# Four moves in the order of a gated cross-attention and expert layer: router, scaling, turn of the maxima, group loads

**Profile.** One profiled execution on the slowest core, in us unless ns is written; L12 is line 12 of the kernel. 1 busy time (PEld: TensorE's weight loads), 2 busy tenths in 40 slices (PEclk: granted clock), 3 DMA queues, 4 the chain that ended last, 5 costly groups with the idle time before them and its releaser, 6 DMA issues.

```text
span 456.6 us, 8400 instructions
## 1 busy us (share of the span) xinstructions
PE 434.2 (95%) x2294; PEld 224.6 (49%) x2294; DVE 313.4 (69%) x719; ACT 268.1 (59%) x564; POOL 223.1 (49%) x345
## 2 busy tenths in 40 slices
PE   8999989999998898999989999999999999999997
PEld 8663443333333333333544465765555555555745
DVE  1884967999998988989345777655655665631674
ACT  1644459999999988999644312034667676631110
POOL 5344536777787777777642677711233233232000
PEclk9999999999999999999988999999999999999999
DMA  8779654334444444343825452322332333312921
GB/s 257 249 202 279 225 181 145 84 84 101 108 108 94 105 96 99 96 99 103 260 71 160 144 204 95 122 88 59 87 89 81 88 90 83 92 48 63 379 98 48
DMA packets 45501, 58.93 MB, mean 129 GB/s; under 512 B 12496, under 2 KB 25680, under 8 KB 45456
## 3 DMA queue, kind: packets, MB, share of 16 engines
q1 hardware_dynamic: 38864, 46.05, 35.9%
q0 software_dynamic: 4960, 10.53, 7.0%
q10 hardware_dynamic: 1632, 1.84, 1.4%
HBM read 36.35 MB, written 19.81 MB: 123 GB/s over the span
## 4 chain that ended last, share of the span: by engine, by line
PE 58%; POOL 13%; issue 9%; DVE 8%; ACT 5%; DMA 3%; SPq 1%; POOLq 0%; ACTq 0%; DVEq 0%
PE PS L1667 11%; PE PS L1777 10%; POOL R L681 9%; PE PS L1680 6%; PE PS L1796 5%; PE PS L1502 4%; PE PS L1772 3%; PE PS L1549 3%; PE PS L1442 3%; PE PS L1389 3%; DVE nmax L941 3%; ACT R L818 3%; PE PS L1623 2%; PE PS L1791 2%; PE PS L1751 2%
## 5 line engine op out<-in xcount | busy, mean ns | idle before, releaser
L941 DVE TENSOR_REDUCE nmax<-PS 128x2 f32<-128x1024 f32 x114 | 133.9, 1211 | 13.3 <-PE PS L1389 13.1
L818 ACT ACTIVATE R<-PS 128x512 f32<-128x512 f32 x256 | 135.7, 630 | 8.2 <-PE PS L1623 7.4
L1623 PE MATMUL PS<-QK 50*128 50x512 f32 x256 | 81.0, 448 | 4.6 <-DMA QK<-mparts 3.1
L681 POOL TENSOR_TENSOR R<-R 128x512 f32<-128x512 f32 x48 | 61.7, 1285 | 41.8 <-ACT R L804 41.7
L720 POOL DMA_INDIRECT token_y<-R,dest x34 | 32.5, 957 | 86.6 <-DVE R L1272 86.3
L1502 PE MATMUL PS<-R 128*32 128x512 f32 x512 | 68.7, 609 | 0.5
L1623 PEld LDWEIGHTS PS<-QK 50*128 50x128 f32 x256 | 35.2, 184 | 63.8 <-ACT R L818 35.4
L1389 PE MATMUL PS<-QK 48*128 48x512 f32 x256 | 57.3, 435 | 9.0 <-DVE nmax L941 6.9
L804 ACT COPY R<-PS 128x512 f32<-128x512 f32 x64 | 38.7, 604 | 20.9 <-PE PS L1502 20.8
L1777 PE MATMUL PS<-R 128*128 x100 | 47.3, 595 | 0.2 <-ACT R L886 0.2
L833 ACT ACTIVATE R<-PS 128x512 f32<-128x512 f32 x16 | 9.6, 598 | 60.7 <-PE PS L1667 60.7
(11 more groups left out here) (181 smaller groups left out, 622.5 us busy)
## 6 DMA issues: line engine op xcount, KB each, us to landing
QK<-q_parts SPq DMA_DIRECT2D x96, 64.0 KB, 2.8
QK<-k_parts SPq DMA_DIRECT2D x96, 64.0 KB, 3.0
k_parts<-R SPq DMA_DIRECT2D x8, 512.0 KB, 4.2
q_parts<-R SPq DMA_DIRECT2D x8, 512.0 KB, 4.6
R<-in_fc_w_dram SPq DMA_DIRECT2D x16, 256.0 KB, 4.5
R<-token_y SPq DMA_DIRECT2D x4, 1024.0 KB, 9.0
R<-slot_x SPq DMA_DIRECT2D x25, 129.0 KB, 2.1
fc<-in_fc_w_dram SPq DMA_DIRECT2D x16, 128.0 KB, 4.4
```

Source lines behind the costliest of these rows:

```text
L681: nc.gpsimd.tensor_tensor(OT[i % 2], OT[i % 2], PART[kt - 1], ALU.add).then_inc(summed, 1)
L818: nc.scalar.activation(PT[:, kt, j, :], PS[:, ring_bank("score", TB * i + kt, j), :], ACT.Exp).then_inc(exp_done, 1)
L941: nc.vector.tensor_reduce(nmax[:, i % 2, at:G * TB:G * TB // 2], PS[:, smax_bank(n):smax_bank(n) + 2, :], AX.X, ALU.max, negate=True).then ...
L1623: mm(PS[:, ring_bank("score", TB * i + kt, j), :], KST[g][at, h, kt * P:(kt + 1) * P], QS[g][at, h, :], start=True, stop=True).then_inc(st ...
```

**Starting point.**

| what | before |
|---|---|
| median of 3 runs | 459.18 us (458.78 to 461.03) |
| the profiled execution's own time | 458.82 us |
| its span | 456.6 us |
| PE busy | 434.2 us (95%) |
| DVE busy | 313.4 us (69%) |
| ACT busy | 268.1 us (59%) |
| POOL busy | 223.1 us (49%) |
| moved by DMA | 58.93 MB, mean 129 GB/s |

**Task.**

```python
# x, ctx: (4, 512, 256); 16 heads of 16; 8 experts, 2 per token
q, k, v = heads(layernorm(x) @ Wq.T + bq), heads(ctx @ Wk.T + bk), heads(ctx @ Wv.T + bv)
attn = softmax(q @ k.T / 4)
x = x + tanh(g_xattn) * ((attn @ v) @ Wo.T + bo)
h = layernorm(x)
top_logits, top_idx = top_k(h @ w_router, 2)
scores = softmax(top_logits)
moe = sum over 2 of scores * ((silu(proj) * gate) @ fc2_w[e])   # proj, gate = split(h @ fc1_w[e])
shared = (silu(h @ gate_w) * (h @ up_w)) @ down_w
x = x + tanh(g_ffn) * (moe + shared)
```

**Modification.** Four orders are changed; no instruction is added or taken away. On SyncE's queue the last two pieces of a group's loads go ahead of the rows of maxima. On GpSimd the scaling of the sixth pair of groups goes ahead of two additions. On VectorE the turn of the maxima comes after the step's second reduction in place of its first. On TensorE the third batch's router and the turn of its logits each come one product group later; the products and the rank keep their places.

```diff
@@ SyncE, in each group i
                     load_group(i + 3, (0, 1))
                     sp.wait_ge(exp_done, G * (TB * i + 1))
-                    load_group(i + 3, (2, 3))
+                    load_group(i + 3, range(2, UNIT))
                 if i + 1 < GROUPS:
                     load_max(i + 1)
-                if 0 < i and i + 3 < GROUPS:
-                    load_group(i + 3, (4, 5))
@@ GpSimd
             rstd_second(0)
+            scale_context(TURNED // 2 - 2)
             add_part(TURNED, 2)
             add_part(TURNED, 3)
-            scale_context(TURNED // 2 - 2)
             rstd_second(1)
@@ VectorE
                         for n in pairs[h:h + 1]:
                             two_max(n)
-                        if kt == 1 and h == 0 and i + 1 < GROUPS:
+                        if kt == 1 and h == 1 and i + 1 < GROUPS:
                             turn_max(i + 1)
@@ TensorE
             gate_or_up(0, 2, 0)
+            gate_or_up(0, 2, 1)
             router(2)
-            gate_or_up(0, 2, 1)
+            gate_or_up(0, 3, 0)
             router_rows(2)
-            gate_up(0, 3)
+            gate_or_up(0, 3, 1)
             gate_or_up(1, 0, 0)
             rank(2)
             h2_transpose(3)
```

**Predicted.** ScalarE was taken as nearly full in the attention groups, its gaps coming by way of TensorE; from about 235 us TensorE bounds. 459.2 - 4.8 + 1.4 - 1.3 = 454.5 us, range 448.5 to 464.0.

**Effect.** The edit cost 3.1% of the run time.

The changed kernel takes 473.44 us (median of 10 runs, 470.21 to 480.58) against 458.98 us for the kernel before on the same chip: ratio 1.0307, 95% interval 1.0269 to 1.0345, slower by some 14 us. Some executions come out 1 to 2 per cent slower than the others of the same kernel; the ratios leave these out, the medians do not. The profiled execution took 477.18 us, 3.7 us above that median; its span is 475.1 us, so the two profiles differ by 18.5 us, more than the medians do.

The account below looks back on a forecast made before the run.

Parts of the forecast that it names:

- I keep a net gain of 1.3 us: Attention groups: at most 5.2 us gained over ten groups, less the later turn and rows issued behind more loads; net 1.3.
- The later turn: Attention groups, VectorE: turning the maxima one pair later lets it reduce while GpSimd splits; the turn comes about 0.65 us later.
- The strongest way to a loss: Rows of maxima bound every group; 14 groups each start 0.65 us or more later, 464.9 us; slower by over 0.5%: 0.30.
- The scaling ahead of the additions: Third batch's first output projection: TensorE's stop and the slowness after it go, 2.11 + 1.76 + about 0.9, together 4.8 us off.
- The later router: Fourth batch: logits, choice and normalised rows come later by most of a 1.88 us product group; 1.4 us on.

**Why the forecast was wrong.**

The forecast was 454.5 us, a gain of 4.5; the kernel became 14 us slower, at 473.44 us, outside the range of 448.5 to 464.0.

**The main cause** is the order of SyncE's queue: all six pieces of a group's loads now go ahead of the rows of maxima. Done alone, this makes the kernel 17.2 us slower (475.08 against 457.92, ratio 1.0403); with it taken out of the change, the ratio falls from 1.0307 to 1.0126; with the turn of the maxima put back instead, it stays at 1.0305. The way it acts is shown too: in every other group the queue stands at a load of scales until GpSimd's scaling is done, then issues twelve loads in 5.8 us (six pieces, each for queries and keys), and only then the rows, in the group read for this 2.0 us after they were ready. TensorE stops for 3.9 to 5.4 us and then has half its clock for 4.5 us or more. With the load of scales moved so that the queue doesn't stand there, and all else as changed, the ratio is 1.0047.

**The step that failed** is "I keep a net gain of 1.3 us" in the groups. It set 5.2 us of waits for the reductions, which did go (0.2 us left), against rows only slightly later. The rows went from 3.1 to 19.6 us of waits, and the profiled stretch up to the first output projection grew by 19.6 us. (That the two figures are equal is chance: 16.5 us more of waits for the rows, 5.0 less for the reductions, and the rest, by the estimate below, is TensorE at a lower clock.) Two things were missed. The forecast noted that the rows are issued "behind more loads" but didn't ask when those loads start: in one group of the kernel before, the queue's timeline shows them starting at 150.59, behind a wait, with eight loads up to 154.25 and the rows ready at 154.85. That left 0.6 us of room, and four more loads at about 0.46 us each take 1.9. And the stops bring a lower clock with them, which the forecast had counted for the projection but not here: behind the four long stops TensorE ran at half clock for 20.5 us in all, by an estimate 10 us lost.

**The later turn** was taken to cost 0.65 us, a reduction less VectorE's wait. Where the rows bind, it costs the whole reduction: 6.16 us from TensorE's start to the next turn in place of 4.91. Made alone it makes the kernel 7 us slower (464.97, ratio 1.0167, 1.0074 to 1.0259). In the change that cost is hidden, since there the loads and not the turn set when the rows leave: the two losses, 17 and 7 us, don't add up.

**The strongest way to a loss** that the forecast named was the right one (the rows of maxima come to bound the groups), but it was priced at 464.9 us, as 0.65 us in each of 14 groups. In fact every other group of the later ones stops, for 3.9 to 5.4 us, and the groups between are 0.6 us quicker than before.

**The scaling ahead of the additions** was worth 4.8 us in the forecast. TensorE's stop of 2.11 us ahead of the third batch's projection went, and the eight products behind it took 2.00 us in place of 3.75. But done alone, in one execution, it shortens the stretch from the first output projection to the end only from 236.64 to 235.65 us. VectorE now makes the choice of the first batch's experts about 5 us earlier, counted from that projection. The seventh scaling on GpSimd waits for a DMA and comes only 0.6 us earlier, so the choice now meets it and the addition right behind it. Four additions of 128x8 elements take 2.79 us in place of 0.77, and TensorE stops 2.49 us at the first batch's rank, which needs the choice, again with slow products behind. The Trainium skill, SBUF — State Buffer, section "SBUF: two separate sides", says that a VectorE operation with two SBUF inputs and a GpSimd operation that reads SBUF share an exclusive lock, and the one that comes second is held for the whole instruction. The traces agree: the four additions took 2.76 to 2.87 us in the four kernels where two GpSimd operations of 1.3 us ran beside them, 1.73 us where only one did (all four moves with the load of scales later), and 0.77 us in the three kernels where none did.

**The later router** was put at 1.4 us. From the fourth batch's output projection to its transposes it is 15.71 us after (280.43 to 296.14), 14.44 before (263.17 to 277.61): 1.27 us. This step was right. Ahead of it, from the first output projection to the fourth batch's, the changed kernel gains 2.34 us (43.21 to 40.87; with the scaling moved alone 1.03), less than half of the 4.8; the difference of the two is the 1.1 us by which all that follows the groups became shorter. The router was not run alone.

What stays open: how the 5.4 to 5.9 us from the rows' issue to TensorE's start divide in the groups with a stop. With the rows issued on time behind the twelve loads they still need 5.8 us; a group of before without a stop needed at most 4.1 (144.34 to 148.47).

**What to carry to other kernels.**

A small transfer that the next stage waits for should not stand behind bulk loads on an in-order queue. Before a queue is reordered, read in its timeline when it last stood waiting and how long it then issues: four issues of 0.46 us looked harmless beside a group of 11 us, but the room was 0.6 us. And a stop that is taken away brings later work forward, onto whatever another engine does at that moment: look what runs there, and whether it moves too.

**What the runs showed of the hardware.**

TensorE's clock falls after quite short stops, but not after all of them. After 4.6 us of idleness the granted clock was 0.51 (near the 1.2 GHz level) for the next 4.5 us. After 2.11 us in the kernel before, eight products took 3.75 us in place of 1.99. With the group loads put back in the changed kernel, stops of 1.83 and 1.86 us were followed by a clock of 0.50; with the turn moved alone, a stop of 2.16 us left it at 1.00, as one of 1.2 us did in the kernel before. The fall can also come late: after a stop of 2.46 us in the changed kernel, at the first batch's rank, the clock was 1.00 for another 1.5 us and then 0.51. So a stop cost about its own length again in some cases and nothing in others, which makes the time of a kernel with many such stops hard to forecast from the waits alone.

Very small operations of VectorE can be held up by GpSimd for longer than they last: 2.0 us more on 0.77.
